# One stage for the qkv products and the range of the logits, in a fused attention and ConvNeXt block

**Profile.** One profiled execution on the slowest core, in us unless ns is written; L12 is line 12 of the kernel. 1 busy time (PEld: TensorE's weight loads), 2 busy tenths in 40 slices (PEclk: granted clock), 3 DMA queues, 4 the chain that ended last, 5 costly groups with the idle time before them and its releaser, 6 DMA issues. The chain is left out here.

```text
span 5545.9 us, 116266 instructions
## 1 busy us (share of the span) xinstructions
PE 4071.9 (73%) x40394; PEld 2582.2 (47%) x40394; DVE 4244.0 (77%) x6728; ACT 2965.2 (53%) x5218; POOL 1516.8 (27%) x1842
## 2 busy tenths in 40 slices
PE   0786783444447787777784665999668999999999
PEld 0333453333336666666663443444334454545454
DVE  6898997999989888888895554000189999999985
ACT  0764660000048787787782655444356666666664
POOL 0103330000036555565563221000122222222220
PEclk9998885555579999999996777999879999999999
DMA  7864763333323333333224777788512222222222
GB/s 299 220 180 138 224 220 85 65 66 70 70 54 83 80 79 83 78 80 83 77 67 158 249 273 254 268 289 292 184 63 81 82 84 79 84 80 86 80 75 63
DMA packets 227818, 724.20 MB, mean 131 GB/s; under 512 B 30347, under 2 KB 128139, under 8 KB 206795
## 3 DMA queue, kind: packets, MB, share of 16 engines
q1 hardware_dynamic: 203402, 589.58, 36.5%
q0 software_dynamic: 24128, 130.26, 6.5%
HBM read 428.25 MB, written 291.50 MB: 130 GB/s over the span
## 5 line engine op out<-in xcount | busy, mean ns | idle before, releaser
L819 POOL TENSOR_TENSOR exp_lo<-exp,exp_hi 128x294 f16<-128x294 f32 x1024 | 774.7, 780 | 553.7 <-ACT exp_hi L890 549.8
L896 ACT ACTIVATE attn_int<-p_psum,scalars 128x588 int8<-128x588 f32 x512 | 384.6, 751 | 995.7 <-PE p_psum L551 969.3
L1581 PE MATMUL out_psum<-gelu_hi,w_parts 128*128 128x448 f16 x2016 | 605.7, 355 | 58.1 <-DVE w_parts L1757 30.7
L915 DVE SCALAR_TENSOR_TENSOR logit_int<-attn_int,scalars,bias_products 128x588 f16<-128x588 int8 x512 | 506.3, 989 | 117.7 <-ACT attn_int L896 88.5
L633 PE MATMUL range_psum<-q_diag,k_diag 128*128 128x196 bf16 x1536 | 293.2, 369 | 369.1 <-DVE p_min L679 362.6
L1653 DVE BATCH_NORM_STATS2 ln_stats<-z_img 128x6 f32<-128x192 f32 x448 | 126.0, 344 | 564.2 <-DMA z_img<-zd 563.6
L1617 ACT ACTIVATE gelu_pair<-h_psum,b_rows,w_unscale 128x448 f32<-128x448 f32 x448 | 325.0, 729 | 414.5 <-PE h_psum L1533 249.8
L861 PE MATMUL o_psum<-a_v,exp_hi 128*128 128x34 f16 x6144 | 383.1, 179 | 193.5 <-DVE a_o L939 183.0
L1317 PE MATMUL conv_psum<-c_in,toeplitz 128*128 128x448 f16 (+1 forms) x2304 | 469.3, 366 | 67.4 <-DMA dwb<-in_L_conv_dw_b_dram 67.3
L1533 PE MATMUL h_psum<-ln_parts_T,w_hi 128*128 128x448 f16 x2016 | 494.7, 354 | 18.5 <-DVE w_in L1716 16.5
L1581 PE MATMUL out_psum<-gelu_lo,w_parts 128*128 128x448 f16 x1344 | 476.0, 354 | 0.0
(11 more groups left out here) (313 smaller groups left out, 9684.7 us busy)
## 6 DMA issues: line engine op xcount, KB each, us to landing
k_diag<-kd SPq DMA_DIRECT2D x128, 384.0 KB, 5.3
toeplitz<-gd SPq DMA_DIRECT2D x48, 1024.0 KB, 16.8
yd<-y_out POOLq DMA_DIRECT2D x16, 2880.0 KB, 28.0
c_in<-yd SPq DMA_DIRECT2D x24, 1920.0 KB, 9.5
zd<-c_out POOLq DMA_DIRECT2D x24, 1792.0 KB, 13.9
z_img<-zd SPq DMA_DIRECT2D x16, 2688.0 KB, 9.4
x_chunk<-in_x_dram SPq DMA_DIRECT2D x12, 3136.0 KB, 9.9
x_img<-in_x_dram SPq DMA_DIRECT2D x16, 2352.0 KB, 16.0
```

The source lines that it names most:

```text
L819: last = nc.gpsimd.tensor_tensor(el[r][:, :, 2 * a, 0:N], src[:, :, a], eh[r][:, :, 2 * a, 0:N], ALU.subtract)
L896: nc.scalar.activation(a1[l % 2][:].rearrange("p (g n) -> p g n", g=G), pp[:, 0:G, 0:HG * N], ACT.Copy, scale=col(s, CP)).then_inc(a1d, 1)
L915: v.scalar_tensor_tensor(a2[r][:], a1[(l - LAG_A2) % 2][:], col(s, RAT), s.bpart[:], ALU.mult, ALU.add).then_inc(a2d, 1)
L1581: last = nc.tensor.matmul(po[:, t, 0:TCH], w, hx[:, f, cols], start=f == 0 and x == 0, stop=f == NF - 1 and x == len(steps) - 1)
```

**Old kernel.**

| what | value |
|---|---|
| median of 3 runs | 5552.63 us (5549.53 to 5571.55) |
| the profiled execution, its span | 5547.89 us, 5545.9 us |
| VectorE, TensorE, ScalarE, GpSimd busy in the span | 4244.0, 4071.9, 2965.2, 1516.8 us |
| first load of `phase_qkv` issued, first DMA of `phase_range` issued | 442.19 us, 852.66 us |
| 550 to 600 us (`phase_qkv`): VectorE, TensorE, ScalarE busy of 50 us | 49.54, 40.66, 33.52 us |
| the same stretch: granted TensorE clock, DMA share, GB/s | 0.80, 0.72, 229 |
| 1150 to 1200 us (`phase_range`): VectorE, TensorE, ScalarE busy of 50 us | 50.00, 22.93, 0.00 us |
| the same stretch: granted TensorE clock, DMA share, GB/s | 0.50, 0.40, 71 |
| 0 to 100 us (`phase_input`): VectorE busy, DMA share by halves | 67.21 us, 0.85 and 0.95 |
| `phase_input`: VectorE waits for chunks of x, in all and longest | 33.8 us in 12 waits, 14.5 us |
| VectorE's one-hot preparation in `phase_range` (lines 643 to 649) | 5.3, 0.2, 1.4 and 5.3 us |

**Computes.**

```python
def fq(x, axis=None):          # int8 fake quantization by the largest magnitude
    amax = jnp.max(jnp.abs(x)) if axis is None else jnp.max(jnp.abs(x), axis=red, keepdims=True)
    scale = jnp.maximum(amax, 1e-12) / 127.0
    return jnp.clip(jnp.round(x / scale), -128.0, 127.0) * scale

qkv = fq(xw) @ fq(Wqkv, axis=0).T + bqkv             # xw: (1024 windows, 49, 192)
q, k, v = jnp.split(qkv, 3, axis=2)
q, k, v = fq(q * 16 ** -0.5), fq(k), fq(v)           # one scale for each whole tensor
attn = jnp.einsum('bhmc,bhnc->bhmn', q, k)           # per window and head, 49 x 49
bias = fq(bias_table[rel_idx], axis=0)               # (12, 49, 49)
attn = fq(fq(attn) + bias[None])                     # two more scales for the whole tensor
```

**Patch.**

`phase_qkv` and `phase_range` become one block, `phase_qkv_and_range`. While TensorE forms the qkv products of one image, it also forms the pair products of the image before, band by band, and VectorE takes their extremes. The first image has no pair products beside it, and the last image's pair products come after the loop. The accumulators hold 4 pairs instead of 8, since the PSUM (TensorE's output memory) is shared: the qkv products get 2 + 2 banks instead of 4 + 4, and the pair products 4 instead of 8. ScalarE does all the placing of q and k that VectorE did. The queue of SyncE stores a unit, waits for the store to land and reads it back. The zeroing of `k_out` is cut to its padding. The bias table's gather, its rounding and its loads move to `phase_input`, between the chunks of x, whose loop is unrolled.

```diff
+    s.bias = s.shared.enter_context(nc.sbuf_tensor("bias", [P, HEADS, N], F32))
...
+        pb = c.enter_context(nc.psum_tensor("bias_psum", [P, 1024], F32))
...
-            peeled(sp, CHN, load)
+            load(0, True)
+            sp.dma_start(rel[:], s.a.rel.unsqueeze(0).broadcast_to([P, N, N])).then_inc(small, 16)
+            sp.wait_ge(tabz, 1)
+            sp.dma_start(tab[:, 0, :], s.a.table[0:P, :]).then_inc(small, 16)
+            sp.dma_start(tab[0:NT - P, 1, :], s.a.table[P:NT, :]).then_inc(small, 16)
+            for i in range(1, CHN):
+                load(i, False)
...
+            pool.wait_ge(bch, 6)
+            g.partition_all_reduce(bs[:, 1, :], bs[:, 0, :], P, RMAX).then_inc(bmax, 1)
...
-            peeled(dve, CHN, reduce)
+            blink = chain(dve, bch)
+            def onehots():
+                blink(v.memset(oh[:], 0.0))
+                dve.wait_ge(iot, 2)
+                blink(v.tensor_copy(iof[:], ioi[:]))
+                dve.wait_ge(small, 48)
+                blink(v.tensor_copy(relf[:], rel[:]))
+                for t in range(2):
+                    ins = v.tensor_scalar(oh[:, t, :, 0:N], relf[:], iof[:, t:t + 1], None, ALU.is_equal)
+                ins.then_inc(ohr, 1)
+
...
+            def evict_bias():
+                dve.wait_ge(bp, 1)
+                blink(v.tensor_copy(bias[:, :, 0:42].rearrange("p h m -> p m h"), pb[:, 0:42 * HEADS].rearrange("p (m h) -> p m h", h=HEADS)))
...
+            def round_bias():
+                dve.wait_ge(bmax, 1)
+                blink(v.tensor_scalar(bs[:, 1, :], bs[:, 1, :], AMIN, None, ALU.max))
...
+            for i in range(CHN):
+                reduce(i, i == 0)
+                if i == 0:
+                    onehots()
+                if i == CHN - 3:
+                    evict_bias()
+                if i == CHN - 2:
+                    round_bias()
...
+            pe.wait_ge(ohr, 1)
+            for m in range(N):
+                o = m * HEADS if m < 42 else 512 + (m - 42) * HEADS
+                for t in range(2):
+                    for w in range(2):
+                        last = nc.tensor.matmul(pb[64 * w:64 * w + 64, o:o + HEADS], oh[:, t, m, :], tab[:, t, :],
+                                                start=t == 0, stop=t == 1, skip_group_check=True)
+            last.then_inc(bp, 1)
...
-def phase_qkv(s):
+def phase_qkv_and_range(s):
...
+    FOUR = 4
+    GRPS = G * UP // FOUR
+    PERB = GRPS // UB
+    ND = 6
...
+        many = [sb(n, [P, G, FOUR, HG * N], F32) for n in ("p_max4", "p_min4")]
...
+        ext = [m[:, :, 0, :] for m in many]
+        e8 = sb("ext_int", [P, HM], I8)
+        pq = c.enter_context(nc.psum_tensor("qk_psum", [P, 2, 512], F32))
+        pv = c.enter_context(nc.psum_tensor("v_psum", [P, 2, 512], F32))
+        ps = c.enter_context(nc.psum_tensor("range_psum", [P, 2, 2, 512], F32))
...
+        def bands(eng, unit, drain):
+
+            unit(0, True, False)
+            with eng.Fori(1, IMG) as i:
+                unit(i, False, True)
+            drain(IMG)
...
+            def load(i, k):
+                src = s.xq[bass.ds(i, 1)].rearrange("b p t n -> (b p) t n")[:, :, k * UB * BAND:(k + 1) * UB * BAND]
+                sp.dma_start(xi[k][0:CK], src).then_inc(ld[k], 16)
+
+            def store(i, k, free):
                 sp.wait_ge(qcv, UB * (2 * i + k + 1))
-                sp.wait_ge(qcs, UB * (2 * i + k + 1))
...
+                if free:
+                    sp.wait_ge(prod, GRPS * (2 * i + k - 1))
                 for pl in range(2):
                     sp.dma_start(vd[:, :, pl * 8:pl * 8 + 8, :], sv[k][pl * N:(pl + 1) * N]).then_inc(st[k], 16)
+            def reload(i, k):
+                sp.wait_ge(st[k], 16 * ND * (i + 1))
+                load_qk(s, sp, bass.ds(2 * i + k, 1), q[k], kt[k], lq[k])
+
             for k in range(2):
-                sp.wait_ge(st[k], 16 * ND * IMG)
+                load(0, k)
+
+            def unit(i, free):
+                for k in range(2):
+                    sp.wait_ge(vmm, UB * (2 * i + k - 1))
+                    load(i, k)
+                    store(i - 1, k, free)
+                    reload(i - 1, k)
+            unit(1, False)
+            with sp.Fori(2, IMG) as i:
+                unit(i, True)
+            for k in range(2):
+                store(IMG - 1, k, True)
+                reload(IMG - 1, k)
...
+            for k in range(2):
+                for j in range(2):
+                    link(nc.gpsimd.memset(sk[k][:, j, :, N:PITCH, :], 0.0))
+            for k in range(2):
                 link(nc.gpsimd.memset(sv[k][:], 1.0))
-                link(nc.gpsimd.memset(sk[k][:], 0.0))
...
+            def qk(i, k, b, j, first):
+                n = 3 * b + (1, 0, 2).index(j)
+                if not (first and k == 0 and n < 2):
+                    pe.wait_ge(qev, 24 * i + 12 * k + n - 1)
+                for t in range(2):
+                    rows = CK + NPART if t == 0 else CK
+                    last = nc.tensor.matmul(pq[:, n % 2, 0:BAND], s.wT[t][:, j * P:(j + 1) * P],
+                                            xi[k][0:rows, t, b * BAND:(b + 1) * BAND], start=t == 0, stop=t == 1)
+                last.then_inc(qmm, 1)
+
+            def values(i, k, b, first):
+                if not (first and k == 0 and b == 0):
+                    pe.wait_ge(vev, 8 * i + 4 * k + b)
+                for m in range(4):
+                    for t in range(2):
+                        rows = CK + NPART if t == 0 else CK
+                        o = b * BAND + m * 2 * N
+                        last = nc.tensor.matmul(pv[0:2 * N, m // 2, m % 2 * C:(m % 2 + 1) * C], xi[k][0:rows, t, o:o + 2 * N],
+                                                s.wT[t][:, 2 * C:3 * C], start=t == 0, stop=t == 1)
+                last.then_inc(vmm, 1)
+
+            def pairs(i, k, x):
+
+                pe.wait_ge(emin, GRPS * (2 * i + k - 2) + x + 1)
+                g = x // FOUR
+                for y in range(FOUR):
+                    j = x % FOUR * FOUR + y
+                    last = nc.tensor.matmul(ps[:, x % 2, y // 2, y % 2 * 256:y % 2 * 256 + HG * N],
+                                            kt[k][:, g].rearrange("p o n -> p (o n)")[:, j::UP],
+                                            q[k][:, g, :, j * N:(j + 1) * N], start=True, stop=True)
+                last.then_inc(prod, 1)
+
+            def unit(i, first, second):
                 for k in range(2):
                     pe.wait_ge(ld[k], 16 * i + 16)
+                    if second:
+                        pe.wait_ge(lq[k], 16 * NLOAD * i)
                     for b in range(UB):
+                        qk(i, k, b, 1, first)
+                        qk(i, k, b, 0, first)
+                        if second:
+                            pairs(i, k, PERB * b)
+                        qk(i, k, b, 2, first)
+                        if second:
+                            pairs(i, k, PERB * b + 1)
+                        values(i, k, b, first)
+                        if second:
+                            pairs(i, k, PERB * b + 2)
+
+            def drain(i):
+                for k in range(2):
+                    pe.wait_ge(lq[k], 16 * NLOAD * i)
+                    for x in range(GRPS):
+                        pairs(i, k, x)
+            bands(pe, unit, drain)
...
+                            nc.scalar.activation(i8b[:, j, :], pq[:, n % 2, 0:BAND], ACT.Copy,
                                                  scale=s.qk8[:, j:j + 1]).then_inc(qev, 1)
-                        act.wait_ge(qev, 24 * i + 12 * k + 3 * b + 1)
+                        if first and k == 0 and b == 0:
+                            act.wait_ge(ones, 7)
                         if not first and b == 0:
                             act.wait_ge(st[k], 16 * ND * i)
-                        nc.scalar.copy(sq[k][0:64, 1, :, 4 * b * N:4 * (b + 1) * N],
-                                       i8[b % 2][0:64, 1, :].rearrange("p (o n) -> p o n", o=2)).then_inc(qcs, 1)
+                        act.wait_ge(qev, 24 * i + 12 * k + 3 * b + 3)
+                        nc.scalar.copy(sq[k][0:64, 1, :, 4 * b * N:4 * (b + 1) * N], i8b[0:64, 1, :].rearrange("p (o n) -> p o n", o=2))
+                        nc.scalar.copy(sq[k][:, 0, :, 4 * b * N:4 * (b + 1) * N], i8b[:, 0, :].rearrange("p (o n) -> p o n", o=2))
+                        for j, r0, r1 in ((1, 64, P), (2, 0, P)):
+                            last = nc.scalar.copy(sk[k][r0:r1, j - 1, :, 0:N, 4 * b:4 * b + 4],
+                                                  i8b[r0:r1, j, :].rearrange("p (o a n) -> p o n a", o=2, a=PAIRS))
+                        last.then_inc(qcv, 1)
...
+            for h in range(2):
+                v.memset(many[0][:, :, 2 * h:2 * h + 2], -3.0e38).then_inc(emax, 1)
+                v.memset(many[1][:, :, 2 * h:2 * h + 2], 3.0e38).then_inc(emin, 1)
+
+            def values(i, k, b, first):
```

(230 more changed lines are left out.)

196 lines of the change are left out of this document (14 added, 182 removed).

**Effect.** Faster: a run takes 5.0% less time than it did.

The changed kernel took 5279.46 us in the median of 3 runs (5274.63 to 5290.24) against 5552.63 us before: a ratio of 0.950 with a 95% interval of 0.9468 to 0.9532, or 273 us less.

The account below looks back on a forecast made before the run. VectorE was taken to bound both stages; the extremes would end 240 us earlier (1347 against 1587), less some 12 us of bias work, with a slightly shorter tail: about 225 us gained, 5,330 us, range 5,290 to 5,410.

Parts of the forecast that it names:

- VectorE bounds both stages, and the placing leaves it: Both old stages: VectorE busy 49.54 and 50.00 of 50 us; the placing of q and k leaves it.
- One extreme of 784 elements costs about 970 ns, a band 6.77 us, a unit 27.1 us: Merged stage: VectorE's time per maximum or minimum over four pairs, read from a line through 1774 and 771 ns.
- 813 + 47: Merged stage: 30 units of 27.1 us make 813 us, and the last image's 24 groups 47 us, ending about 1347 us.
- The extremes before end near 1587 us: Old second stage: 192 maxima and 192 minima at 1774 ns, 681 us, from 905.78 us on.
- the tail: End of the stretch: claimed to be a few microseconds shorter after the change.
- 768 short extremes cost 64 us more than 384 long ones: Extremes on VectorE: 745 us instead of 681 with four pairs each, which gives 64 us back.
- ScalarE's seven instructions make 3.6 us a band and hide: Merged stage: ScalarE's work per band, near 513 ns an instruction, was to hide beside VectorE's 6.77 us.
- TensorE fits even at a granted clock of 0.50: Merged stage: TensorE's matmuls were to fit within VectorE's time even at the clock of 0.50.
- The bias work adds some 12 us to the first stage: First stage: transfers that fill the bias work must wait while VectorE prepares one-hot rows, adding some 12 us.
- The way through HBM must fit into 27 us, with little or no wait: Merged stage: 22 us of storing and reading back plus last placing; a miss of 2 us a unit would cost 60 us.
- The way to the other side, units of 36 us: Merged stage: stores, reads and the load of x slow each other, ending at about 5,590 us; 0.05 for slower.

**Why the prediction was right in its mechanism and wrong in its size.**

The main cause of the gain is the placing of q and k leaving VectorE, the engine that has hardly any idle time in either stage. With the three placing copies put back on VectorE inside the merged stage, the kernel took 5523.36 us instead of 5279.46, and the attention stage began 246.9 us later, of a gain of 277.9 us there. The remaining 31 us are what the merge gives with the bias table's move: with that move alone undone, attention began 33.4 us later. By this difference the merge itself is worth next to nothing, with 25 us lost in it to the shorter instructions; it is what lets the placing move. The smaller accumulators and the shorter zeroing of `k_out` were not run alone. With the placing moved to ScalarE and the stages left apart, attention began 152.5 us later than before, because ScalarE needed 4.12 us a band where VectorE had needed 2.93. Part of what placing cost VectorE came from GpSimd: with the three copies back on VectorE, the copy of k on 64 partitions took 1,271 ns where GpSimd's copies of v ran beside it, and 491 ns in the two bands where they did not. That is 0.78 of the 2.05 us a band, and no run tried to keep the two apart instead of moving the placing.

The step of the forecast that failed is the price of VectorE's extremes: it charged 0.97 us for each, and they followed each other every 0.88 us.

- *VectorE bounds both stages, and the placing leaves it.* Right: it is busy 50.00 of 50 us in the merged stage.
- *One extreme of 784 elements costs about 970 ns, a band 6.77 us, a unit 27.1 us.* This is the term that was mis-sized. The forecast took the mean duration of an instruction in the rows as the time until the next. Durations overlap: extremes follow at 0.88 us with a recorded 0.96, so a band took 6.15 us and a unit 24.6. From the first extreme (504.0 us) to the last (1285.2 us) it took 781 us, where the forecast had 813 + 47 = 860.
- *The extremes before end near 1587 us.* The same error: 384 instructions 1.70 us apart, not 1.774, ended at 1557.9 us. This one hid part of the other: 79 us too long after and 29 us too late before leave 50 us, and the miss was 51 us. That the two agree so well is luck, since two smaller errors nearly cancel: the first extreme came 51.6 us after the merged stage began, not 45, and 240 us less 12 and a few more for the tail is some 230, not the 225 that the forecast carried on. A rule on this stands in the Trainium skill, "Perfetto Trace Analysis", section "Optimizing Scalar/DVE Operations": the overhead of an instruction shows about twice in a profile, as half of it runs beside the next one. The trace agrees: 0.08 us of each recorded duration lie beside the next instruction, at 784 elements as at 1,568, and two short extremes cost 0.064 us more than a long one by the distance of starts, but 0.146 us by recorded durations (2 x 0.960 - 1.774).
- *768 short extremes cost 64 us more than 384 long ones.* Too much by the same overlap: 2 x 0.881 - 1.698 = 0.064 us for each added instruction, 25 us in all.
- *ScalarE's seven instructions make 3.6 us a band and hide.* They hide, but the two that rearrange k take 876 ns each and the three roundings 586, not 513, and seven in a row took 4.12 us with the stages apart. In the first image, where nothing hides them, a band took 4.70 us and the image 46 us instead of 35; the first extreme followed 5 us behind it, not 10.
- *TensorE fits even at a granted clock of 0.50.* Not shown either way: it was granted 0.70 to 0.84 in the merged stage, and VectorE did not wait for it.
- *The bias work adds some 12 us to the first stage.* It added 10.3 us: the next stage's first VectorE instruction came at 137.28 us, not 127.00.
- *The way through HBM must fit into 27 us, with little or no wait.* It had to fit into 24.6 us and did, with a wait of 5.1 us for the first unit and one of 0.8 us later. Without the running minimum a unit took 20.5 us and TensorE waited 3.4 us in each for the read back, so there were at most about 4 us of room.
- *The way to the other side, units of 36 us,* did not come near.

**What to carry to other kernels.**

Before costing a stream of like instructions on a busy engine, take the distance of their starts from a timeline; the mean duration is longer by what runs beside the next one, and over hundreds of instructions that was 79 us of 860. Moving work off the bounding engine pays only where the receiving engine has time: here that took two stages with different idle engines, run side by side. Once it has paid, look for the next bound; here ScalarE's bands and a round trip through HBM together stood about 4 us behind VectorE in every unit.

**What the runs showed of the hardware that was not expected.**

ScalarE's copies that turn the order of 392 elements around took 876 ns, against 513 ns for copies that keep it, with 64 partitions as with 128. VectorE's copy of 64 partitions into that order took 1,259 ns and its copy of 128 partitions 494 ns, with GpSimd's copies of v running beside the first. The partitions do not make the difference. With the placing back on VectorE in the merged stage, the first two bands fell before GpSimd's copies began at 473.67 us, and the pair of copies took 1.00 us instead of 1.79:

```profile
466.83 1.00 DVE L683 CAST k_out<-qk_i 64x392 bf16<-64x392 int8 x2
...
475.96 1.79 DVE L683 CAST k_out<-qk_i 64x392 bf16<-64x392 int8 x2
```

A row of two holds both copies. The copy of 64 partitions took 491 ns in the mean of those two bands and 1,271 ns in that of the 126 others, the copy of 128 partitions 492 and 494 ns. Only two bands show the short time, so GpSimd's part rests on them.

TensorE's granted clock was 0.50 of 2.4 GHz, that is 1.2 GHz, from 500 us to the end of the qkv stage that ScalarE paced (one run), at 41 busy us of 50, where the same stage paced by VectorE had 0.80 to 0.86 at 39 to 41: 168 matmuls in 50 us against about 240. ScalarE was busy 49.18 of those 50 us, so the low clock itself cost little there.
